# Latent attention: PSUM banks exchanged, values and logits computed the other way round

### Which function is being tuned?

```python
Q = (hs @ q_w + q_b).reshape(B, S, H, HD).transpose(0, 2, 1, 3)     # H = 16, HD = 16
K = (hs @ k_w + k_b).reshape(B, S, H, KPH).transpose(0, 2, 1, 3)    # KPH = 8
V = (hs @ v_w + v_b).reshape(B, S, H, KPH).transpose(0, 2, 1, 3)
scores = jnp.einsum('bhsk,bhtk->bhst', Q[..., :KPH], K) / math.sqrt(KPH)
attn = jax.nn.softmax(scores, axis=-1)
ao = jnp.einsum('bhst,bhtv->bhsv', attn, V)
...
mla_out = ao @ o_w + o_b
probs = jax.nn.softmax(mla_out @ router_w + router_b, axis=-1)      # 8 experts
topw, topi = jax.lax.top_k(probs, 2)
```

### What was edited?

The scores get two banks and the shifted scores three. V is computed with its 128 features on the partitions and all 512 tokens as columns (6 products in place of 24); ScalarE adds the bias and copies it to SBUF (VA), TensorE transposes it (VT), and VectorE copies the result (VB), which it read with the bias added before. V moves from gap 10 to gap 8, with VT in gap 11. The logits are treated alike, with 8 rows: RL, one gap earlier than before, then a copy by ScalarE (RC), a transpose (RT) in the gap where RL was, and the addition of the bias by VectorE (LG).

```diff
-        S_BANKS = 3
+        S_BANKS, T_BANKS = 2, 3
...
-        put(10, "tensor", ("V",), ahead=True); put(12, "vector", ("VB",), ahead=True)
+        put(8, "tensor", ("V",), ahead=True); put(9, "scalar", ("VA",), ahead=True); put(11, "tensor", ("VT",), ahead=True); put(12, "vector", ("VB",), ahead=True)
...
-        put(end + 18, "tensor", ("RL",))
+        put(end + 17, "tensor", ("RL",)); put(end + 17, "scalar", ("RC",)); put(end + 18, "tensor", ("RT",))
...
                         elif kind == "V":
                             pe.wait_ge(weights_split, 2)
+                            last = sum_of_parts(nc, m, lambda k: wvh[:, k, :], lambda k: wvl[:, k, :], lambda k: xth[:, k, :], lambda k: xtl[:, k, :], KD)
+                        elif kind == "VT":
+                            pe.wait_ge(*act_s.at(j, "VA"))
                             for t in range(TT):
-                                tok = slice(P * t, P * t + P)
-                                last = sum_of_parts(nc, m[:, LAT * t:LAT * t + LAT], lambda k: xth[:, k, tok], lambda k: xtl[:, k, tok], lambda k: wvh[:, k, :], lambda k: wvl[:, k, :], KD)
+                                last = nc.tensor.transpose(m[:, P * t:P * t + P], vt[:, P * t:P * t + P], ident[:, :])
...
-                            pe.wait_ge(*act_s.at(*bank_before(j, "X", 2, a, t, s)))
-                            last = nc.tensor.matmul(ps_t[:, s % 2, :], pad[:, a, s, P * t:P * t + P], shifted[:, a, :], start=True, stop=True)
+                            pe.wait_ge(*act_s.at(*bank_before(j, "X", T_BANKS, a, t, s)))
+                            last = nc.tensor.matmul(ps_t[:, (16 * a + 4 * t + s) % T_BANKS, :], pad[:, a, s, P * t:P * t + P], shifted[:, a, :], start=True, stop=True)
...
                             pe.wait_ge(*dve_s.at(j, "ML", KD - 1))
+                            last = sum_of_parts(nc, m[0:E_, :], lambda k: wrh[:, k, :], lambda k: wrl[:, k, :], lambda k: mth[:, k, :], lambda k: mtl[:, k, :], KD)
+                        elif kind == "RT":
+                            pe.wait_ge(*act_s.at(j, "RC"))
                             for t in range(TT):
-                                tok = slice(P * t, P * t + P)
-                                last = sum_of_parts(nc, m[:, E_ * t:E_ * t + E_], lambda k: mth[:, k, tok], lambda k: mtl[:, k, tok], lambda k: wrh[:, k, :], lambda k: wrl[:, k, :], KD)
+                                last = nc.tensor.transpose(m[:, P * t:P * t + P], lt[:, P * t:P * t + P], ident[:, :])
...
-                            op = vv.tensor_tensor(vn[:, :, :], ps_m[:, bank["V",], :].rearrange("p (t n) -> p t n", n=LAT), vb[:, :].unsqueeze(1).broadcast_to([P, TT, LAT]), ALU.add)
+                            op = vv.tensor_copy(vn[:, :, :], ps_m[:, bank["VT",], :].rearrange("p (t n) -> p t n", n=LAT))
...
+                        elif kind == "VA":
+                            act.wait_ge(*pe_s.at(j, "V"))
+                            act.wait_ge(*pe_s.at(shift(j, -1), "VT"))
+                            op = nc.scalar.activation(vt[:, :], ps_m[:, bank["V",], :], ACT.Identity, bias=vb[:, 0:1], scale=1.0)
+                        elif kind == "RC":
+                            act.wait_ge(*pe_s.at(j, "RL"))
+                            act.wait_ge(*pe_s.at(shift(j, -1), "RT"))
+                            op = nc.scalar.copy(lt[0:E_, :], ps_m[0:E_, bank["RL",], :])
```

More of the change, by code:

```diff
@@ L1439, in latent_attention @@
         one_rows = sb("one_rows", [P, 1])
-        vb, orow, rrow = sb("vb", [P, LAT]), sb("orow", [P, D]), sb("rrow", [P, E_])
+        vb, orow, rrow = sb("vb", [P, 1]), sb("orow", [P, D]), sb("rrow", [P, E_])
+        vt, lt = sb("vt", [P, SEQ]), sb("lt", [P, SEQ])
         ocol = sb("ocol", [P, KD])
@@ L1472, in latent_attention @@
         ps_s, ps_t, ps_a, ps_m = (ctx.enter_context(nc.psum_tensor(f"{name}_{n}", [P, banks, SEQ], F32))
-                                  for n, banks in (("ps_s", S_BANKS), ("ps_t", 2), ("ps_a", 1), ("ps_m", 2)))
+                                  for n, banks in (("ps_s", S_BANKS), ("ps_t", T_BANKS), ("ps_a", 1), ("ps_m", 2)))
         weights_in, small_in, hi_split, weights_split, zeroed = [sem(f"weights_in{n}") for n in range(4)], sem("small_in"), sem("hi_split"), sem("weights_split"), sem("zeroed")
@@ L1549, in latent_attention @@
         bank = {k: n % 2 for n, k in enumerate(misc)}
-        emptied = {"T": (dve_s, "XL"), "Y": (dve_s, "YL"), "V": (dve_s, "VB"), "BT": (dve_s, "AO"), "CT": (dve_s, "CL"),
-                   "POS": (dve_s, "PT"), "MT": (dve_s, "ML"), "MO": (dve_s, "MO"), "RL": (dve_s, "LG"), "TM": (dve_s, "QM")}
+        emptied = {"T": (dve_s, "XL"), "Y": (dve_s, "YL"), "V": (act_s, "VA"), "VT": (dve_s, "VB"), "RT": (dve_s, "LG"), "BT": (dve_s, "AO"), "CT": (dve_s, "CL"),
+                   "POS": (dve_s, "PT"), "MT": (dve_s, "ML"), "MO": (dve_s, "MO"), "RL": (act_s, "RC"), "TM": (dve_s, "QM")}
         def owner(eng):
@@ L1569, in _ @@
                            (raw_r[:, :, :], w["router_w"].rearrange("(k p) n -> p k n", p=P)), (raw_o[:, 0, :], w["o_w"][0:P, :])]
-                small = [(yb[:, :], w["base_b"]), (one_rows[:, :], w["one_rows"]), (vb[:, :], w["v_b"].partition_broadcast(P)),
+                small = [(yb[:, :], w["base_b"]), (one_rows[:, :], w["one_rows"]), (vb[:, :], w["v_b"]),
                          (orow[:, :], w["o_b"].partition_broadcast(P)), (rrow[:, :], w["router_b"].partition_broadcast(P)),
@@ L1620, in _ @@
                 pe_s.start(pe)
-                pe.wait_ge(zeroed, 3)
+                pe.wait_ge(zeroed, 4)
                 def steps(i, run):
@@ L1721, in _ @@
                 nc.vector.memset(mrow[:, :, :, :], 0.0).then_inc(zeroed, 1)
-                dve.wait_ge(zeroed, 2)
+                nc.vector.memset(lt[:, :], 0.0).then_inc(zeroed, 1)
+                dve.wait_ge(zeroed, 3)
                 nc.vector.memset(v[:, :, :, KPH:KPH + 1], 1.0).then_inc(zeroed, 1)
-                dve.wait_ge(zeroed, 3)
+                dve.wait_ge(zeroed, 4)
                 def split_weights(*which):
@@ L1789, in steps @@
                         elif kind == "VB":
-                            dve.wait_ge(*pe_s.at(j, "V"))
+                            dve.wait_ge(*pe_s.at(j, "VT"))
                             dve.wait_ge(*pool_s.at(shift(j, -1), "VV"))
-                            op = vv.tensor_tensor(vn[:, :, :], ps_m[:, bank["V",], :].rearrange("p (t n) -> p t n", n=LAT), vb[:, :].unsqueeze(1).broadcast_to([P, TT, LAT]), ALU.add)
+                            op = vv.tensor_copy(vn[:, :, :], ps_m[:, bank["VT",], :].rearrange("p (t n) -> p t n", n=LAT))
                         elif kind == "M":
@@ L1832, in steps @@
                         elif kind == "LG":
-                            dve.wait_ge(*pe_s.at(j, "RL"))
-                            op = vv.tensor_tensor(A3(lg), ps_m[:, bank["RL",], 0:TT * E_].rearrange("p (t e) -> p t e", e=E_), per_expert(rrow), ALU.add)
+                            dve.wait_ge(*pe_s.at(j, "RT"))
+                            op = vv.tensor_tensor(A3(lg), ps_m[:, bank["RT",], :].rearrange("p (t e) -> p t e", e=P)[:, :, 0:E_], per_expert(rrow), ALU.add)
                         else:
@@ L1898, in steps @@
                                 act.wait_ge(*pe_s.at(j if u >= 0 else shift(j, -1), "A", u % 16 // 4, u % 4))
-                            op = nc.scalar.activation(pt[:, t % 2, s, :], ps_t[:, s % 2, :], ACT.Exp, scale=KPH ** -0.5)
+                            op = nc.scalar.activation(pt[:, t % 2, s, :], ps_t[:, (16 * a + 4 * t + s) % T_BANKS, :], ACT.Exp, scale=KPH ** -0.5)
                         elif kind == "OT":
@@ L2417 @@
     host["L1_ffn_one_rows"] = np.tile(ones.reshape(1, VAR * KPH), (1, P // (VAR * KPH))).T
+    host["L1_ffn_v_b"] = host["L1_ffn_v_b"].reshape(P, 1)
     host["L1_ffn_o_b_cols"] = host["L1_ffn_o_b"].reshape(KD, P).T
```

### Where does the old version spend its time?

One profiled execution on the slowest core, in us unless ns is written; L12 is line 12 of the kernel. 1 busy time (PEld: TensorE's weight loads), 2 busy tenths in 40 slices (PEclk: granted clock), 3 DMA queues, 4 the chain that ended last, 5 costly groups with the idle time before them and its releaser, 6 DMA issues. The chain is left out here.

```text
span 3344.2 us, 61178 instructions
## 1 busy us (share of the span) xinstructions
PE 2795.7 (84%) x16250; PEld 1983.8 (59%) x16251; DVE 1982.4 (59%) x3657; ACT 1286.5 (38%) x2719; POOL 1071.8 (32%) x1447
## 2 busy tenths in 40 slices
PE   5998999989899948868888888868888888818992
PEld 4676666666666647756666666634544444417992
DVE  3666656566565657755555555566656666535664
ACT  3555554545555512212221221134444444514443
POOL 4334343343434211135555555400111111121225
PEclk8999999999999979989999999979889888969996
DMA  1101111111101121131111010032222221033225
GB/s 62 39 24 43 40 26 40 29 40 35 31 30 30 33 75 38 38 111 29 30 31 31 27 31 22 24 93 51 63 63 63 63 54 53 25 123 120 72 72 194
DMA packets 146407, 175.46 MB, mean 52 GB/s; under 512 B 21002, under 2 KB 109730, under 8 KB 145570
## 3 DMA queue, kind: packets, MB, share of 16 engines
q1 hardware_dynamic: 135076, 149.96, 15.5%
q0 software_dynamic: 6912, 18.96, 1.5%
q10 hardware_dynamic: 4224, 4.19, 0.4%
HBM read 90.89 MB, written 37.06 MB: 38 GB/s over the span
## 5 line engine op out<-in xcount | busy, mean ns | idle before, releaser
L560 ACT ACTIVATE soft_probs<-soft_ps_s,soft_mx 128x512 f32<-128x512 f32 x512 | 347.4, 684 | 395.6 <-DVE soft_mx L479 370.3
L1796 DVE TENSOR_REDUCE mla_mx<-mla_ps_s 128x1 f32<-128x512 f32 x512 | 333.9, 684 | 241.2 <-PE mla_ps_s L1656 210.0
L479 DVE TENSOR_REDUCE soft_mx<-soft_ps_s 128x1 f32<-128x512 f32 x512 | 329.1, 684 | 237.1 <-PE soft_ps_s L389 224.6
L1899 ACT ACTIVATE mla_pt<-mla_ps_t 128x512 f32<-128x512 f32 x512 | 292.6, 600 | 394.9 <-PE mla_ps_t L1668 361.5
L389 PE MATMUL soft_ps_s<-soft_ks,soft_qs 128*128 128x512 f32 x1024 | 309.1, 421 | 13.6 <-ACT soft_probs L560 13.6
L398 PE MATMUL soft_ps_p<-ident,soft_probs 128*128 128x128 f32 x2048 | 266.5, 273 | 12.5 <-issue 6.2
L398 PEld LDWEIGHTS soft_ps_p<-ident,soft_probs 128*128 128x128 f32 x2048 | 236.6, 141 | 47.1 <-issue 7.5
L389 PEld LDWEIGHTS soft_ps_s<-soft_ks,soft_qs 128*128 128x128 f32 x1024 | 170.6, 189 | 147.6 <-issue 59.1
L489 DVE COPY soft_pt<-soft_ps_p 128x512 f32<-128x512 f32 x256 | 175.3, 685 | 137.5 <-PE soft_ps_p L398 132.7
L1656 PE MATMUL mla_ps_s<-mla_stack,mla_pad 128*128 128x512 f32 x512 | 235.2, 466 | 23.7 <-DVE mla_mx L1796 18.6
L407 PE MATMUL soft_ps_a<-soft_pt,soft_v 128*64 128x512 f32 x1024 | 251.8, 613 | 0.0
(11 more groups left out here) (350 smaller groups left out, 6737.1 us busy)
## 6 DMA issues: line engine op xcount, KB each, us to landing
soft_rrep<-inverse SPq DMA_DIRECT2D x128, 128.0 KB, 2.9
mla_pad<-mla_stack SPq DMA_DIRECT2D x256, 64.0 KB, 2.0
moe_xt<-by_expert SPq DMA_DIRECT2D x72, 129.0 KB, 2.1
soft_ks<-soft_ks SPq DMA_DIRECT2D x64, 128.0 KB, 2.3
decay_ks<-decay_ks SPq DMA_DIRECT2D x64, 128.0 KB, 2.4
raw<-in_L_ffn_w SPq DMA_DIRECT2D x16, 512.0 KB, 8.5
mla_stack<-mla_yh SPq DMA_DIRECT2D x128, 64.0 KB, 2.1
soft_xc<-in_L_attn_x SPq DMA_DIRECT2D x8, 512.0 KB, 4.2
```

Of the source, the lines that this page charges most:

```text
L479: op = vv.tensor_reduce(out=mx[:, h, t:t + 1], in_=ps_s[:, s_bank(4 * h + t), :], axis=AX.X, op=ALU.max, negate=True)
L560: op = nc.scalar.activation(probs[:, h % 2, t, :], ps_s[:, s_bank(4 * h + t), :], ACT.Exp, bias=mx[:, h, t:t + 1], scale=1.0, accum_out=rs ...
L1796: op = vv.tensor_reduce(out=mx[:, a, t, s:s + 1], in_=ps_s[:, (16 * a + 4 * t + s) % S_BANKS, :], axis=AX.X, op=ALU.max, negate=True)
L1899: op = nc.scalar.activation(pt[:, t % 2, s, :], ps_t[:, s % 2, :], ACT.Exp, scale=KPH ** -0.5)
```

### How long did it take before?

| what | value |
| --- | --- |
| time, median of 3 | 3339.65 us |
| profiled execution: its time, its span | 3345.92 us, 3344.2 us |
| busy share of the span: PE, PEld, DVE, ACT, POOL | 84%, 59%, 59%, 38%, 32% |
| M, L1796, DVE: x512 | 333.9 us, 684 ns each |
| X, L1899, ACT: x512 | 292.6 us, 600 ns each |
| S, L1656, PE: x512, first to last start | 235.2 us, 2206.9 to 2907.0 us |
| ST, L1668, PE: x512 | 224.5 us |
| six 512-wide products of a key projection, first start to the next step's start | 2621.38 to 2622.87 us |
| four transposes of a 128 x 128 tile (L1686), start to the next step's start | 2584.20 to 2584.56 us |

### Faster or slower?

The kernel needs nearly the same time, 0.37% less.

The change takes 3332.17 us (median of 13 runs) against 3342.93 us for the kernel before beside it: ratio 0.9963, 95% interval 0.9954 to 0.9973, so 10.8 us faster by the medians and 0.37% by the ratio, where 24 us were forecast. Two disturbed runs of the change, of 4082 and 6566 us, are left out of the ratio. The profiled execution took 3332.17 us, its span is 3330.4 us.

What follows compares the result with a forecast made beforehand. The prediction took TensorE to bound the eight rounds of the latent attention. It summed 26 + 12 - 4 - 10 = 24 us gained, giving 3316 us, between 3280 and 3352, with faster at 0.68.

Steps and rivals of the forecast that it cites:

- the gain of the turned products: Latent attention, eight rounds: wide products and transposes replace narrow ones; 26 us direct, about 12 by the clock, less 4.
- 26 direct: TensorE's path, values and logits: 3.8 + 3.28 - 2 x 1.9 = 3.3 us a round, about 26 us over eight.
- 12 by the clock: Low-clock stretches behind the narrow products: part should go, 1 to 2 us a round, about 12 us in all.
- 4 for a wait on a copy: The logits' turn: a new wait for one of ScalarE's copies, about 0.5 us a round, 4 us lost.
- The values' term: Values on TensorE: 24 narrow products in about 3.8 us a round, replaced by six wide products and four transposes, 1.9 us.
- the logits' term: Logits on TensorE: 3.28 us of narrow products a round, replaced by six wide products and four transposes, 1.9 us.
- the net price of the banks: Exchange of banks: a third relieves shifted scores, two tighten scores; a net loss of about 10 us.
- The way to the other side: With two banks of scores TensorE waits for VectorE, about 6 us a round, 48 in all; end near 3363 us; slower 0.22.

### Why was the prediction right in direction and wrong in size?

- **The main cause of the measured 10.8 us is a gain of 24.5 us from the turned products, of which the exchange of banks takes about 14.** With values and logits turned and the banks left at three and two the kernel took 3318.52 us against 3343.01, ratio 0.9930 (0.9911 to 0.9949); with the banks alone exchanged it took 3357.39 us, ratio 1.0045 (1.0027 to 1.0062). That turning shortens the path, and that two banks for scores cost more than a third for shifted scores returns, was foreseen and right. Both sizes were off, and to the same side: 34 - 10 = 24 us forecast, 24.5 - 14 = 10.5 by these runs, 10.8 us measured.
- **The larger miss is the gain of the turned products: put at 34 us (26 direct, 12 by the clock, less 4 for a wait on a copy), measured 24.5 us, with an interval of 17 to 30.** Where it was missed is seen when each round is cut at two starts on TensorE, the next sequence's first transposes (its values come behind them) and its first scores (the logits come behind those). Sums over the seven rounds from the second on, of one execution each:

| kernel | first transposes to first scores, us | first scores to the next first transposes, us |
| --- | --- | --- |
| before | 176.2 | 444.6 |
| values turned | 152.6 | 455.1 |
| logits turned | 178.7 | 435.4 |
| both turned | 153.6 | 442.7 |
| banks exchanged | 168.1 | 458.8 |
| the change | 152.0 | 457.0 |

- **The values' term did not fail.** The part of the round in which they lie gave 22.6 us with both turned, against 15 us direct and a share of the 12. They had been read too small, as 24 products in 3.8 us from the first 18; with the last ones, at the lower clock, they held TensorE for 2636.01 - 2631.72 = 4.3 us.
- **The step that failed is the one for the other part of the round, the logits' term and its share of the clock.** (3.28 - 1.9) x 8 - 4 = 7 us and the rest of the 12 were forecast there; 1.9 us came. Two waits had been put at nothing. The logits, moved one gap ahead, stand before the low part of their own input: 15.7 us in place of 6.3, while the copy that was priced at 4 us costs 1.9. And TensorE now waits ahead of the first scores for the transfers of keys and queries, 2.3 to 3.1 us in each of six rounds; behind that wait of 3.05 us in the change the granted clock averages 0.54 for 3.4 us, about 1.6 us a round by (1 - 0.54) x 3.4, an estimate. In the kernel before, the low stretch behind the narrow values (0.50 from 2634 to 2639 us) had ended before the first scores at 2641.50. That turning the logits alone brought 6.7 us, near the 7, is luck as far as the terms go: the wait for their input took 14.1 us there, 7.8 more than before, and the clock gave something back.
- **Turning the values alone brought 8.7 us, and the clock is why it was not more.** In the execution of the table the part with the values gave 23.6 us, the other lost 10.5: in three of the rounds the logits, still narrow, and what follows ran longer at the lower clock, one stretch for 70.53 us at 0.84 in place of 66.68 us at 0.90, with the same work.
- **The transfers limit what the values can give.** With the values turned, the first scores come 22.1 to 22.3 us behind the first transposes in the fourth to seventh round, with two banks of scores or three, and also with the turned values' products done three times over. That is 2.8 x 8 = 22 us more of TensorE's work, and it moved the ratio to before only from 0.9963 to 0.9973, within the intervals; part of it came back through the clock, 0.95 over 500 us of rounds in place of 0.93.
- **The smaller miss is the net price of the banks: put at 10 us, measured at 14.4 us alone.** In the table the exchange adds 14.2 us to the right column on the kernel before, where the left one gave 8.1 us back in that execution, and 14.3 us on the turned products, where the left one gave 1.6. The step set two waits of weight loads against each other, 81.7 us for ScalarE's exponentials and 75.5 us for VectorE's maxima, as if each belonged to its own bank. They are not independent. TensorE works in order: held ahead of scores, it comes later to shifted scores and mostly finds a free bank. With the products turned, cutting the banks of scores from three to two, and those of shifted scores left at two, brought the shifted scores' wait from 62.8 to 15.8 us, and the kernel took 3339.54 us against 3344.55. So the third bank of shifted scores could earn only about 6 us (5.0 us faster than before without it, 10.8 with it), and the third bank of scores was worth about 19.5 (24.5 less 5.0). The way to the other side that the prediction named, 48 us for TensorE's waits on VectorE, had the right mechanism at more than twice its size.
- **The clock.** Over 500 us of rounds it came back from 0.88 to 0.93 with both turned, but only to 0.89 with the values alone and 0.90 with the logits alone. The two parts alone add up to 15.4 us, both together brought 24.5; the intervals touch, and whether they really bring more together stays open.
- **What could have been seen before.** Four transfers fill the first padded tile; they are issued about 0.64 us apart, and each lands 2.0 us after its issue in the median. The burst of eight, for two tiles, in the kernel before and in the kernel after, then TensorE's first transposes, the product behind the narrow values and the first scores, all three before:

```profile
2633.98 5.11 SPq L1594 DMA_DIRECT2D mla_pad<-mla_stack  x8
```

```profile
2628.19 5.11 SPq L1595 DMA_DIRECT2D mla_pad<-mla_stack  x8
```

```profile
2615.78 0.65 PE L1638 MATMUL mla_ps_m<-ident,mla_xc 128*128 128x128 f32 x4
...
2636.01 1.94 PE L1677 MATMUL mla_ps_a<-mla_pt,mla_v 128*32 128x512 f32 x8
...
2641.50 0.51 PE L1656 MATMUL mla_ps_s<-mla_stack,mla_pad 128*128 128x512 f32 x1 [1.22 <-DVE mla_mx L1796]
```

So the fourth lands at about 2633.98 + 3 x 0.64 + 2.0 = 2637.9 us before, an estimate; the same sum for the kernel after gives 2632.1, and its wait ended at 2632.23. The scores of before start at 2641.50, so 3.6 us of slack a round was all that could be won ahead of this place, in values, clock and other waits together. It was won: 2641.50 - 2615.78 = 25.7 us before and 2632.23 - 2610.17 = 22.1 us after, with the wait at its end. The Trainium skill's page "DMA: Bandwidth & Descriptors", section "Anatomy of one DMA — SWDGE (gpsimd) path", gives about 2.0 us of fixed cost for a transfer, whatever its size, on GpSimd's path. The transfers here, of 64 KB and issued by SyncE, come close to that with their 2.0 us from issue to landing.

- **Narrow products.** The logits' 24 products of 8 columns start 0.11 us apart at the full clock, as do the values' first ones of 128 columns, so the columns do not set the pace; each brings a weight load of 128 columns. The Trainium skill's page "TensorE: Matmul & The Clock Gate", section "Back-to-back issue gap", says that the spacing is set by the weight load and the product together. This trace agrees in kind; the page's figure for 128 columns is about 81 ns, the trace has 110 ns here, and the measurement decides.

### What carries over to other kernels?

When two steps of one in-order engine each wait for a buffer, their waits can't be netted from the profile: holding one relieves the other. Here, by the medians, a third bank was worth 19.5 us with VectorE as the consumer and 6 us with ScalarE; VectorE is the busier of the two, but that this is the reason was not tested. Before a stretch of work is counted as gain, look at what the next step waits for and when that lands: a transfer chain that was covered with 3.6 us of slack becomes the new wait, and the clock falls behind it. And when a step is moved ahead, look at when its own input is ready: much of the logits' gain went into a wait that rose from 6.3 to 15.7 us. A change that joins two edits is worth taking apart: here the products gained 24.5 us and the banks gave 14 of it back.

### What was not expected of the hardware?

A wait of 3.05 us on a transfer was followed by 3.4 us at a mean granted clock of 0.54, in which the product of four weight tiles with the values took 1.94 us in place of 1.06. In the same round a wait of 1.94 us for VectorE was followed by 6.9 us at 0.52, and one of 2.00 us ahead of the logits by 3.7 us at 1.00:

```profile
2589.30:2593.00 3.70, 3.39 (x20) 1.40 (x20) 0.69 (x1) 1.06 (x2) 0.00 (x0) 1.00 0.00 0
```

```profile
2602.00:2608.90 6.90, 6.30 (x21) 3.06 (x22) 3.21 (x12) 1.19 (x2) 1.23 (x6) 0.52 0.00 0
```

So the length of one wait alone does not say whether the clock falls behind it. And with a weight load of 128 columns each, products of 8 columns started no closer together, 0.11 us, than those of 128.
